# Deferring the recurrent block's last vector step into the next tile, and splitting the weight waits

**Profiler page.** How to read it: one execution, slowest core, us unless ns; L and a number is a source line. 1 busy time by engine, 2 the same in 40 slices (tenths; PEclk the granted TensorE clock), 3 DMA queues, 4 the chain that set the end, 5 groups by cost and what they waited for, 6 DMA issues and landing times.

```text
span 3379.5 us, 32142 instructions; the slowest of 8 cores (3349.0 to 3379.5 us)
## 1 busy us (share of the span) xinstructions
PE 2873.1 (85%) x13160; PEld 1246.3 (37%) x13160; DVE 705.7 (21%) x1273; ACT 475.2 (14%) x741; POOL 245.1 (7%) x349
## 2 busy tenths in 40 slices
PE   0037767775999999999999999999999999999994
PEld 0013333332444444443444444444444444444442
DVE  0116566653001200210021011101200210021003
ACT  1112322211001110111002010101110111102001
POOL 1033525200000000000000000000000000000000
PEclk9998878887999999999999999999999999999997
DMA  9999999804434353345434434354453435524531
GB/s 135 125 113 133 123 134 143 105 26 150 150 137 150 140 184 137 136 151 174 162 125 147 174 140 150 137 176 151 147 186 131 150 145 176 185 100 138 183 127 62
DMA packets 262383, 476.11 MB, mean 141 GB/s; under 512 B 204700, under 2 KB 204700, under 8 KB 216988
## 3 DMA queue, kind: packets, MB, share of 16 engines
q1 hardware_dynamic: 54080, 335.58, 29.0%
q0 software_dynamic: 182816, 132.18, 23.9%
q10 hardware_dynamic: 25344, 6.29, 2.1%
HBM read 482.44 MB, written 81.79 MB: 167 GB/s over the span
## 4 chain that ended last, share of the span: by engine, by line
PE 69%; DMA 4%; DVE 1%; ACT 1%; issue 1%; DVEq 0%; SPq 0%; ACTq 0%; POOL 0%; POOLq 0%
PE pre L611 52%; PE y2a L632 7%; PE y2b L632 7%; DMA w1sl<-w1s 4%; PE pre L618 2%; DVE y L668 0%; PE pmu L645 0%; DVE y L664 0%; PE psq L650 0%; DVEq L96 0%; DMA wosl<-wos 0%; PE y2b L637 0%; PE y2a L637 0%; PE psq L568 0%; ACT g_bf L750 0%
## 5 line engine op out<-in xcount | busy, mean ns | idle before, releaser
L611 PE MATMUL pre<-maskedA,w1sl 128*128 128x512 bf16 x8192 | 1832.4, 383 | 50.4 <-DMA w1sl<-w1s 50.4
L611 PEld LDWEIGHTS pre<-maskedA,w1sl 128*128 128x128 bf16 x8192 | 785.1, 98 | 1031.8 <-issue 135.5
L774 ACT ACTIVATE interA<-pre 128x512 bf16<-128x512 f32 x256 | 152.8, 597 | 1765.3 <-PE pre L618 1765.2
L446 PE MATMUL pj<-xn_fm,wiT 128*128 128x512 bf16 x512 | 128.1, 417 | 146.3 <-DMA woT<-wnat_s 113.2
L632 PE MATMUL y2a<-interA,wosl 128*128 128x512 bf16 x1024 | 237.9, 393 | 1.1 <-ACTq L96 1.1
L632 PE MATMUL y2b<-interA,wosl 128*128 128x512 bf16 x1024 | 226.2, 379 | 0.3 <-DMA wosl<-wos 0.3
L707 DVE COPY mask_bf<-pmb 4x512 bf16<-4x512 bf16 x8 | 3.3, 412 | 989.5 <-PE pmb L578 989.5
L162 POOL DMA_DIRECT2D w1s<-w x256 | 187.7, 770 | 262.1 <-issue 262.1
L632 PEld LDWEIGHTS y2a<-interA,wosl 128*128 128x128 bf16 x1024 | 102.2, 100 | 133.9 <-issue 21.8
L541 POOL DMA_DIRECT2D wosl<-wos x64 | 33.8, 530 | 1616.1 <-PE y2a L632 1305.0
L632 PEld LDWEIGHTS y2b<-interA,wosl 128*128 128x128 bf16 x1024 | 100.0, 98 | 121.5 <-issue 0.7
(11 more groups left out here) (118 smaller groups left out, 1250.1 us busy)
## 6 DMA issues: line engine op xcount, KB each, us to landing
w1sl<-w1s SPq DMA_DIRECT2D x256, 1024.0 KB, 4.8
wosl<-wos POOLq DMA_DIRECT2D x64, 1024.0 KB, 5.2
w1s<-w POOLq DMA_DIRECT2D x256, 128.0 KB, 19.6
x_a<-x SPq DMA_DIRECT2D x8, 2048.0 KB, 17.2
x_b<-x SPq DMA_DIRECT2D x8, 2048.0 KB, 16.0
out<-y POOLq DMA_DIRECT2D x8, 2048.0 KB, 8.6
wos<-wo POOLq DMA_DIRECT2D x8, 1024.0 KB, 45.1
xnbf_s<-xn_fm SPq DMA_DIRECT2D x8, 1024.0 KB, 19.8
```

The source lines that it names most:

```text
L446: ins = te.matmul(pj[b][:, :], wT[:, k * D + c * 128: k * D + (c + 1) * 128], xn2_fm[:, k * TT:(k + 1) * TT], start=(k == 0), stop=(k == K ...
L611: ins = te.matmul(pre[b][:, :], w1sl[gi % 2][:, off:off + 128], maskedA[:, (e * KC + k) * TT:(e * KC + k + 1) * TT], start=first, stop=False)
L774: ti(sc.activation(interA[:, i_abs * TT:(i_abs + 1) * TT], pre[b][:, :], AF.Gelu), "pre_F%d" % b, 1)
```

**Old kernel.**

- time, median of 2 runs: 3380.52 us (3379.08 to 3381.96)
- the profiled execution's own time: 3381.34 us
- its span, slowest core (core 4): 3379.5 us
- spans of the eight cores: 3349.0 to 3379.5 us
- TensorE matmul busy: 2873.1 us (85%)
- VectorE busy: 705.7 us (21%)
- ScalarE busy: 475.2 us (14%)
- TensorE busy from 240 to 280 us: 30.89 of 40 us, granted clock 0.93
- TensorE busy from 600 to 640 us: 33.10 of 40 us, granted clock 0.95
- TensorE busy from 680 to 720 us: 29.11 of 40 us, granted clock 0.85
- first load of block B issued: 788.4 us

**Task.**

```python
xn = layernorm(x)
# layer s: recurrent mixer on rmsnorm(xn)
n = rmsnorm(xn) * norm_w
f = maximum(sigmoid(n @ w_forget.T), 0.9)
v = n @ w_input.T
o = sigmoid(n @ w_output.T)
h_t = f_t[..., None] * h_(t-1) + (1 - f_t)[..., None] * v_t[..., None, :]   # per head, 128 x 128
s = xn + o * h.sum(axis=-1)
# layer g: one of 4 experts per token, on xn
e = argmax(xn @ W_router)
g = silu(layernorm(gelu(xn @ W1[e] + b1[e]) @ Wo + bo + xn))
out = x + s * g
```

**Patch.** Weights: the input matrix is cast and transposed first, then forget, then output, and each has semaphores of its own, so that the input projection of tile 0 waits for its own matrix alone. The last two VectorE operations of tile t move behind xn2_fm of tile t + 1 (`defer_tail`). TensorE's small transposes of the row of scales for tile t + 1, and ScalarE's copy of that row, move into tile t, between forget and output projection; the matmul that spreads the row stands before the transposes of xn_tm.

```diff
-            wTs = [wfT, wiT, woT]
+            wTs = [wiT, wfT, woT]
...
@@ -142,9 +142,9 @@
                     g.iota(pidx[:, :], [[1, 1]], channel_multiplier=1,
                            allow_small_or_imprecise_dtypes=True)
                     DR(g, "s_prep")
-                    for widx, src in enumerate([wf, wiw, wow]):
+                    for widx, src in enumerate([wiw, wf, wow]):
                         ti(g.dma_start(out=wnat_s[widx * D:(widx + 1) * D, :], in_=src[:, :]),
-                           "s_wnat", 16)
+                           "s_wn%d" % widx, 16)
                     wr_src = wr[:, :].rearrange("(k p) e -> p k e", p=128)
                     ti(g.dma_start(out=wr_bf[:, :].rearrange("p (k e) -> p k e", k=KC),
                                    in_=wr_src), "s_wr", 16)
@@ -195,13 +195,13 @@
                 @blockA.scalar
                 def _(sc):
                     def wt_transposes():
-                        W(sc, "s_wnat", 48)
                         for widx in range(3):
+                            W(sc, "s_wn%d" % widx, 16)
                             for k in range(KC):
                                 ti(sc.dma_start_transpose(
                                     wTs[widx][:, k * D:(k + 1) * D],
                                     wnat_s[widx * D:(widx + 1) * D, k * 128:(k + 1) * 128]),
-                                   "s_wt", 16)
+                                   "s_wt%s" % "ABC"[widx], 16)
 
                     def accum_piece(t, i):
                         if i == 0:
@@ -225,10 +225,10 @@
 
                     accums(0)
                     sqrtf(0)
+                    W(sc, "trB_R0", 1)
+                    ti(sc.copy(rrow_bf[0:1, :], trB[0][0:1, 0:TT]), "s_rrow", 1)
                     accums(1)
                     for t in range(NT):
-                        W(sc, "trB_R0", t + 1)
-                        ti(sc.copy(rrow_bf[0:1, :], trB[0][0:1, 0:TT]), "s_rrow", 1)
                         if t + 1 < NT:
                             sqrtf(t + 1)
                         if t == 0:
@@ -241,6 +241,9 @@
                                              AF.Sigmoid), "pj_F%d" % b, 1)
                             if c % 2 == 1 and t + 2 < NT:
                                 accum_piece(t + 2, c // 2)
+                        if t + 1 < NT:
+                            W(sc, "trB_R0", t + 2)
+                            ti(sc.copy(rrow_bf[0:1, :], trB[0][0:1, 0:TT]), "s_rrow", 1)
                         for c in range(KC):
                             r = 24 * t + 16 + c
                             b = r % 2
@@ -291,6 +294,16 @@
                         v.drain()
                         v.tensor_tensor(stt[:, 72:76], stt[:, 44:48], stt[:, 68:72], OP.mult)
                         DR(v, "sv_xn", "s_xfree")
+
+                    def defer_tail(tp):
+                        W(v, "ss_o", tp + 1)
+                        v.drain()
+                        v.tensor_tensor(negu_bf[:, :], o_fm[:, :], negS_bf[:, :], OP.mult)
+                        W(v, "s_sw", 16 * tp)
+                        W(v, "ss_xnev", tp + 1)
+                        v.drain()
+                        ti(v.tensor_tensor(s_bf[:, :], xn_fm[tp % 2][:, :], negu_bf[:, :],
+                                           OP.subtract), "sv_s", 1)
 
                     vstats(0)
                     xnts(0)
@@ -312,6 +325,8 @@
                                                    norw_cm[:, k:k + 1], trB[1][:, :],
                                                    OP.mult, OP.mult)
                         DR(v, "sv_x2ev", "trB_F1")
+                        if t >= 1:
+                            defer_tail(t - 1)
                         for c in range(KC):
                             r = 24 * t + c
                             b = r % 2
@@ -384,14 +399,7 @@
                                                  init, OP.mult, OP.add)
                         if t + 2 < NT:
                             vstats(t + 2)
-                        W(v, "ss_o", t + 1)
-                        v.drain()
-                        v.tensor_tensor(negu_bf[:, :], o_fm[:, :], negS_bf[:, :], OP.mult)
-                        W(v, "s_sw", 16 * t)
-                        W(v, "ss_xnev", t + 1)
-                        v.drain()
-                        ti(v.tensor_tensor(s_bf[:, :], xn_fm[t % 2][:, :], negu_bf[:, :],
-                                           OP.subtract), "sv_s", 1)
+                    defer_tail(NT - 1)
                     DR(v, "bar")
 
                 @blockA.tensor
@@ -400,12 +408,16 @@
                     for t in range(NT):
                         W(te, "sv_xn", t + 1)
                         W(te, "sv_lgF", t)
-                        W(te, "s_rrow", t)
-                        ins = None
-                        for sub in range(SUB):
-                            ins = te.transpose(trB[0][0:1, sub * 128:(sub + 1) * 128],
-                                               stt[:, 72 + sub:73 + sub], ident_f[:, :])
-                        ti(ins, "trB_R0", 1)
+                        if t == 0:
+                            ins = None
+                            for sub in range(SUB):
+                                ins = te.transpose(trB[0][0:1, sub * 128:(sub + 1) * 128],
+                                                   stt[:, 72 + sub:73 + sub], ident_f[:, :])
+                            ti(ins, "trB_R0", 1)
+                        W(te, "trB_F1", t)
+                        W(te, "s_rrow", t + 1)
+                        ti(te.matmul(trB[1][:, :], ones_bf[0:1, :], rrow_bf[0:1, :],
+                                     start=True, stop=True), "trB_R1", 1)
                         for k in range(KC):
                             g_ = 8 * t + k
                             p_ = g_ % 2
@@ -417,10 +429,6 @@
                                     xn_tm[:, sub * D + k * 128: sub * D + (k + 1) * 128],
                                     ident_bf[:, :])
                             ti(ins, "trA_R%d" % p_, 1)
-                        W(te, "trB_F1", t)
-                        W(te, "s_rrow", t + 1)
-                        ti(te.matmul(trB[1][:, :], ones_bf[0:1, :], rrow_bf[0:1, :],
-                                     start=True, stop=True), "trB_R1", 1)
                         W(te, "ss_xnev", t + 1)
                         if t == 0:
                             W(te, "s_wr", 16)
@@ -434,9 +442,9 @@
                                     start=(k == 0), stop=(k == KC - 1))
                         ti(ins, "s_lgR", 1)
                         W(te, "sv_x2ev", t + 1)
-                        if t == 0:
-                            W(te, "s_wt", 16 * 24)
                         for pi, wT in enumerate([wiT, wfT, woT]):
+                            if t == 0:
+                                W(te, "s_wt%s" % "ABC"[pi], 16 * KC)
                             for c in range(KC):
                                 r = 24 * t + pi * KC + c
                                 b = r % 2
@@ -457,6 +465,14 @@
                                     ti(te.matmul(vbp[b][:, :], ones_bf[:, :],
                                                  v_bf[:, h * TT:(h + 1) * TT],
                                                  start=True, stop=True), "vb_R%d" % b, 1)
+                                if t + 1 < NT:
+                                    W(te, "sv_xn", t + 2)
+                                    ins = None
+                                    for sub in range(SUB):
+                                        ins = te.transpose(
+                                            trB[0][0:1, sub * 128:(sub + 1) * 128],
+                                            stt[:, 72 + sub:73 + sub], ident_f[:, :])
+                                    ti(ins, "trB_R0", 1)
                     DR(te, "bar")
 
         with contextlib.ExitStack() as esB:
```

More of the change, by code:

```diff
@@ L71, in build_core @@
         sem_names = [
-            "s_x0", "s_x1", "s_xfree", "gp_cst", "s_wnat", "s_wr", "s_bias", "s_wt", "s_prep", "s_sel",
+            "s_x0", "s_x1", "s_xfree", "gp_cst", "s_wn0", "s_wn1", "s_wn2", "s_wr", "s_bias", "s_wtA", "s_wtB", "s_wtC", "s_prep", "s_sel",
             "ss_acc", "sv_st", "ss_rr", "sv_xn", "s_xnw0", "s_xnw1", "s_sw",
```

**After the run.** Run time went down by 0.66%.

The changed kernel took 3360.25 us (median of 11 executions), against 3380.42 us of the kernel before. The ratio is 0.9934, with a 95% interval of 0.9913 to 0.9955: faster by some 22 us (3380.4 x 0.0066), where 55 us were forecast. The medians are over all executions, while the ratios and their intervals leave out those in which one die ran at a lower clock than the other: two of the eleven here (the other nine have a median of 3358.44 us), and two of the four with the deferral undone, which is why that experiment has no ratio.

What follows compares the result with a forecast made beforehand. Block A was taken as bound by the order of work: weight transposes before tile 0, then serial VectorE runs between tiles. Terms: 36.6 + 30 - 12 = 55 us; 3380.5 - 55 = 3325 us, range 3308 to 3347 us.

Steps and rivals of the forecast that it cites:

- the start: Tile 0: with split waits the output projection begins when the last weight lands, about 222 us instead of 258.75; gain 36.6 us.
- the deferral: Passages between tiles: two VectorE operations move off the path to the next projections; net 4.3 us x 7 = 30 us.
- the late loads of x: Tiles: x loads follow the deferred store; a stall of 2 to 3 us in each of five, 12 us lost.
- block B: The part after block A's first 788 us: not touched by the change, starts as much earlier as block A ends.
- the forecast's rule: Tile 0: the output projection can begin when the last weight lands, the same 24 transposes taking the same time.
- The strong way to the other side: Late x loads stretch to some 30 us, sigmoids wait 15 us each in five tiles, stores late too: about 3390 us.

**Why the prediction was wrong.**

The direction was right and the size was not: 3325 us forecast, 1.6% less, and 3360 us measured, 0.66% less. The main cause is that two in-order instruction streams held the gain back: ScalarE's, which had to issue every weight transpose before its first sigmoid, and SyncE's, whose load of x came to stand behind the deferred store of s_bf. With the transposes issued from SyncE's stream, and each load of x issued ahead of that store, the kernel took 3309.48 us, ratio 0.9782 to the kernel before, where the change as built has 0.9934. Of the 55 us forecast, 20 were missing at the start, 1 in the deferral and 11 in the late loads of x; block B started 21.9 us earlier.

**The start: forecast 36.6 us, measured 16.6.** This is the gain up to the output projection of tile 0, from letting each projection wait for its own weight matrix alone. The step that failed was "the input and forget projections fit under the transposes of the later matrices", so that the output projection could begin when the last weight lands. TensorE's part fits, but the forget projection needs its PSUM banks emptied by ScalarE, and ScalarE issued transposes without a break from 111.73 to 228.82 us. TensorE stood 29.38 us for the first sigmoid. The missing 20 us (19.6 as means of eight cores, where the forecast's rule gives 254.4 - 218.2 = 36.2) have two parts. First, the output projection started 21.8 us after the last transpose was issued, where 9.3 us was the time that the last weight needed to land in the kernel before (208.9 to 218.2, the start of its first projection): 12.5 us. With the transposes issued from SyncE's stream that gap was 10.2 us. Second, the transposes began 6.8 us later and ended 7.1 us later. ScalarE's copy of the row of scales had moved ahead of its sums over the second tile of x; it waited for TensorE (4.69 us on the slowest core), and the transposes are issued behind those sums (this is read from the traces; no run isolated it, but in all three kernels with this order they begin at 113.2 to 113.6 us as a mean of cores, against 106.6 before). I had taken the time of the last weight as unchanged, without following ScalarE's stream up to it. The trace of the kernel before had the row for the first part: the issues of the input weight's transposes alone are a block of 40.77 us on ScalarE's queue. With the transposes moved to SyncE's stream the first sigmoid stood 5 us behind the start of the forget projection, and the output projection began 22.8 us earlier.

The Trainium skill says in "DMA: Bandwidth & Descriptors", section "Issuing engines are not separate DMA queues", that starting transfers from several engines saves only the time on the sequencer, "which is usually small relative to the DMA itself". The trace does not agree in the size: on the slowest core of the changed kernel eight transposes took 33.6 to 42.7 us to issue, up to 8.7 us for one, where one took 5.7 to 20.4 us from issue to landing. That issuing time was what kept the sigmoids waiting.

**The deferral: forecast 4.3 us on each of seven passages, 30 us, measured 29.2.** The two VectorE operations moved from the end of a tile to behind xn2_fm of the next; 29.2 us is what that gives with each load of x issued ahead of the deferred store (502.1 to 472.9 us for the seven). The mechanism was right: as means of cores, TensorE's standstill ahead of the copies of xn_fm fell from 71.5 to 25.0 us, 46.5 where 47 were forecast, and its new wait for the first v_bf copies is 16.1 us, 2.3 a passage where 2.5 were forecast. That the total agrees so closely is in part luck, for two terms that the forecast left out nearly cancel. One is a cost: the transposes of the row of scales now stand between forget and output projection, and with the deferral undone the seven passages took 506.8 us, 4.7 more than before the change. The other is a gain: against that kernel the deferral is worth 33.9 us, 3 more than its waits account for, and TensorE's own work took 370.5 us instead of 373.9 (six cores with complete records), at a mean granted clock of 0.88 instead of 0.83.

**The late loads of x: forecast 12 us, measured 23.** The mechanism was named, and the 15 us from issue to need were right (576.10 to 591.07 us in one passage, where ScalarE's wait begins). The term was mis-sized: I took a stall of 2 to 3 us in each of five tiles, as if the two PSUM banks hid half of ScalarE's wait. ScalarE's waits add up to 23.5 us per core, and with the loads issued a tile ahead the passages became 23.0 us shorter. The two numbers are alike, but the cost came in two parts. TensorE stood 18.8 us for forget sigmoids as a mean of cores, against 2.3 with the loads early: 16.5 us, so the banks hid about 7 of the 23.5 (in one passage a wait of 5.33 us showed at TensorE as 3.84). The rest is TensorE's own work, 377.2 us against 370.5 on the six cores with complete records: 112 projection matmuls a core, against 85, began about 0.43 us after the one before instead of 0.22. These are the spacings at the lower and the upper level of the granted clock (1.2 and 2.4 GHz), whose mean over the passages was 0.87 against 0.88. So the stops also cost time at the lower clock, a term that the forecast did not have. Some loads were also longer than the 21.9 us that I had seen: up to 24.0.

**Block B: forecast untouched, and it was.** Its length is 2579.5 us before and 2583.5 after, as a mean of cores in one execution each, and 2579.1 with both streams put in order; nothing of size was given back there.

**The strong way to the other side**, loads of 30 us and 15 us lost for each, did not come: on the slowest core the longest load took 24.0 us and the longest wait for x was 9.21 us.

**What to carry to other kernels.**

When an operation is deferred, follow every in-order stream that waits for its result, down to the transfer issues behind that wait: a store moved later takes the loads behind it along, and here that cost 23 us of the 29 that the deferral gives. When a wait is split so that work can begin earlier, check that every engine which that work needs is free at the earlier time; an engine that is issuing transfers is not, and here 24 of them took it 117 us. Where a landing time is close to the time available, count the wait in full: two banks hid 7 us of 23.5 here, and TensorE's slower work after the stops took as much again. When one stream is reordered, look also at what its transfers now run beside: a load moved forward came to stand among the weight transposes.

**What the runs showed of the hardware that had not been expected.**

Issuing a DMA transpose held the issuing engine's stream for 1.3 to 8.7 us, 24 of them for 117 us on the slowest core of the changed kernel, and SyncE's stream was held in the same way: 33.53 us for eight, 43.59 for the next eight and 30.98 for the last. Who issues them made little difference to how long they take in all (103.4 us from SyncE against 102.6 from ScalarE, means of cores), only to who is held.

The end of the transposes differs from core to core by up to 26 us in one execution (203.0 to 228.8 us in the changed kernel), and the start of block B by 41 us (736.3 to 777.3). The time is set by the slowest core, and so a repair at the start is best judged by the mean of the cores, beside the measured ratio.
